# Stacked key and query parts moved by way of DRAM, in an attention kernel on eight cores

**Profiler page.** How to read it: one execution, slowest core, us unless ns; L and a number is a source line. 1 busy time by engine, 2 the same in 40 slices (tenths; PEclk the granted TensorE clock), 3 DMA queues, 4 the chain that set the end, 5 groups by cost and what they waited for, 6 DMA issues and landing times.

```text
span 118.3 us, 3750 instructions; the slowest of 8 cores (115.1 to 118.3 us)
## 1 busy us (share of the span) xinstructions
PE 85.6 (72%) x1549; PEld 48.2 (41%) x1550; DVE 70.7 (60%) x153; ACT 55.7 (47%) x117; POOL 28.5 (24%) x66
## 2 busy tenths in 40 slices
PE   6979757653009998002999898769989999998860
PEld 2223524211008776002455444434443545676640
DVE  0442796642207599100989999998999950624341
ACT  0511140424003785300457869768785877647200
POOL 7914020546600360800000200200112000008601
PEclk9995999998555899855599999999999999999998
DMA  3788982256510123132000000000000000000100
GB/s 88 103 192 180 166 100 66 55 94 94 98 21 0 39 64 103 42 92 77 0 0 6 0 6 0 6 0 6 0 6 0 6 0 6 0 6 8 44 22 22
DMA packets 7744, 5.36 MB, mean 45 GB/s; under 512 B 1300, under 2 KB 7316, under 8 KB 7716
## 3 DMA queue, kind: packets, MB, share of 16 engines
q1 hardware_dynamic: 6264, 4.51, 19.4%
q10 hardware_dynamic: 1464, 0.63, 2.8%
HBM read 2.51 MB, written 0.26 MB: 23 GB/s over the span
## 4 chain that ended last, share of the span: by engine, by line
PE 41%; DVE 15%; SPq 12%; DMA 11%; issue 9%; ACTq 6%; ACT 4%; POOLq 1%; POOL 0%; DVEq 0%
PE ps L706 13%; DVE hm L981 10%; PE ps L674 7%; SPq L387 6%; DMA qs<-qparts 6%; PE ps L622 6%; ACTq L845 6%; SPq L392 5%; DMA base<-in_rope 4%; PE ps L498 3%; PE ps L505 2%; PE ps L715 2%; PE ps L721 1%; ACT pr L884 1%; PE ps L687 1%
## 5 line engine op out<-in xcount | busy, mean ns | idle before, releaser
L884 ACT ACTIVATE pr<-ps 128x512 f32<-128x512 f32 (+3 forms) x80 | 40.3, 552 | 29.0 <-PE ps L687 22.2
L981 DVE TENSOR_REDUCE hm<-ps 128x2 f32<-128x1024 f32 (+3 forms) x32 | 31.2, 1019 | 9.3 <-PE ps L622 8.9
L622 PE MATMUL ps<-kb,qs 51*64 51x512 bf16 (+3 forms) x176 | 14.9, 362 | 15.6 <-DMA qs<-qparts 8.2
L706 PE MATMUL ps<-pr,v 128*9 128x128 f32 (+3 forms) x432 | 21.7, 310 | 0.8 <-issue 0.5
L674 PE MATMUL ps<-qs,kb 51*64 51x128 bf16 (+3 forms) x432 | 16.0, 245 | 1.8 <-ACT pr L884 1.6
L981 DVE TENSOR_REDUCE negm<-ps 128x2 f32<-128x1024 f32 (+3 forms) x16 | 12.3, 819 | 8.4 <-PE ps L629 8.3
L674 PEld LDWEIGHTS ps<-qs,kb 51*64 51x64 bf16 x432 | 9.3, 108 | 12.0 <-ACT pr L884 7.3
L622 PEld LDWEIGHTS ps<-kb,qs 51*64 51x64 bf16 x176 | 5.4, 111 | 19.2 <-issue 9.3
L706 PEld LDWEIGHTS ps<-pr,v 128*9 128x9 f32 x432 | 9.2, 90 | 6.9 <-issue 3.4
L461 POOL CAST mcut<-negm 128x8 bf16<-128x8 f32 (+1 forms) x8 | 1.5, 188 | 38.7 <-DVE negm L986 37.1
L498 PE MATMUL ps<-warm 128*128 128x512 bf16 x20 | 7.9, 573 | 1.2 <-DVE warm L946 1.2
(11 more groups left out here) (110 smaller groups left out, 110.5 us busy)
## 6 DMA issues: line engine op xcount, KB each, us to landing
kb<-kparts SPq DMA_DIRECT2D x24, 64.0 KB
rope<-in_rope SPq DMA_DIRECT2D x1, 512.0 KB, 7.8
xk<-in_x_keys SPq DMA_DIRECT2D x3, 128.0 KB, 5.3
qs<-qparts ACTq DMA_DIRECT2D x12, 32.0 KB
qs<-qparts SPq DMA_DIRECT2D x12, 32.0 KB
late<-in_late SPq DMA_DIRECT2D x1, 320.0 KB, 4.8
wqk<-in_first SPq DMA_DIRECT2D x2, 128.0 KB, 4.5
xo<-in_x_own SPq DMA_DIRECT2D x1, 256.0 KB, 8.2
```

Source lines behind the costliest of these rows:

```text
L622: mm = pe.matmul(ps[R * e:R * (e + 1), bank + c, col:col + n], lhs, rhs, start=(c, e) not in opened, stop=True, skip_group_check=True)
L706: mm = pe.matmul(ps[VQ * i:VQ * i + VC, PV_BANK, at:at + w], v[:, kt, c * PAIRS + 2 * g + e, :], pr[:, n % PR, c, col:col + w], start=(kt ...
L884: act.activation(pr[:, u % PR, c, 0:w], ps[:, S_BANK[S_AT["s", u, c] % S_RING], 0:w], ACT.Exp, scale=SCALE).then_inc(exp_done, 1)
L981: ins = dve.tensor_reduce(to[:, :, x - xs[0]], ps[:, bank:bank + 2, col:col + n], AX_X, ALU.max, negate=True)
```

**Timings so far.**

| | us |
|---|---|
| median of 3 runs (lowest to highest) | 120.66 (119.84 to 121.72) |
| profiled execution, own time | 120.39 |
| its span, slowest core (fastest core) | 118.3 (115.1) |
| busy: PE, VectorE, ScalarE, GpSimd | 85.6, 70.7, 55.7, 28.5 |

**Computes.**

```python
H = 16
HD = D // H
...
qkv = (x @ qkv_w + qkv_b).reshape(Bx, Tx, 3, H, HD).transpose(2, 0, 3, 1, 4)
q, k, v = (qkv[0], qkv[1], qkv[2])
...
q = _apply_rotary(q, rope)
k = _apply_rotary(k, rope)
scores = jnp.einsum('bhqd,bhkd->bhqk', q, k) * scale
scores = jnp.where(causal_mask, -jnp.inf, scores)
attn = jax.nn.softmax(scores, axis=-1)
out = jnp.einsum('bhqk,bhkd->bhqd', attn, v)
...
# the linear map of the second part
x_freq = jnp.fft.fft(x, axis=-1)
y_freq = jnp.einsum('bnd,do->bno', x_freq, w)
y = jnp.real(jnp.fft.ifft(y_freq, axis=-1))
return y + bias
...
x = x + _L0_attn_ref(_layernorm(x, axis=-1), L0_attn_qkv_w, L0_attn_qkv_b, L0_attn_out_w, L0_attn_out_b)
x = x + _L0_ffn_ref(_layernorm(x, axis=-1), L0_ffn_w_freq_real, L0_ffn_w_freq_imag, L0_ffn_bias)
```

**Patch.** Each cut part is stored to a DRAM scratch with one DMA for its slots (the query part 0, whose slots don't lie evenly, takes two), the part repeated by a broadcast, and one DMA for each side of a half fetches the stacked rows of all six slots back. SyncE issues all of these; ScalarE issues none of them. The keys' second half and first half lie in separate blocks of `kb`. Quad 1's low maxima too (`m3` to `m5`) are taken from fp32 queries and keys. VectorE cuts the first half of the keys, ScalarE takes the square root of the first half's variance and normalizes the second half, and the projections of the second half come later in the order. There are 15 warm-up matmuls rather than 20. The rows of the maxima are copied by ScalarE for one side and by VectorE for the other, as in the kernel before; the unused other way of copying them is gone.

```diff
-F32_BATCHES = 1
+F32_BATCHES = 2
...
-WARM_UPS = (12, 8)
+WARM_UPS = (8, 4, 3)
...
-    "x m0 m1 k0 m2 k1 q0 r0 q1 m3 m4 s0 v0 s1 m5 m6 v1 m7 m8 s2 f0 r1 m9 m10 f1 s3 f2 m11 s4 m12 s5 m13 f3 m14 r2 p0.0 r3 p0.1 m15 s6 m16 p0.2 p0.3 s7 m17 "
...
+    "m0 m1 x m2 m3 m4 r0 m5 k0 k1 m6 m7 q0 q1 v0 s0 m8 v1 m9 m10 s1 f0 r1 m11 f1 s2 f2 s3 m12 m13 s4 f3 m14 s5 m15 r2 r3 m16 s6 p0.0 p0.1 s7 m17 p0.2 p0.3 "
...
-    "r0 k0 e0.0 q0 e0.1 v0 k1 q1 e1.0 v1 e1.1 e2.0 e2.1 f0 r1 f1 e3.0 e3.1 e4.0 e4.1 e5.0 e5.1 f3 r2 r3 e6.0 e6.1 p0 e7.0 e7.1 e8.0 e8.1 e9.0 e9.1 e10.0 "
...
+    "x r0 k0 v0 q0 e0.0 e0.1 v1 k1 q1 e1.0 f0 e1.1 r1 f1 e2.0 e2.1 e3.0 e3.1 e4.0 e4.1 f3 e5.0 e5.1 r2 r3 e6.0 e6.1 e7.0 e7.1 e8.0 e8.1 e9.0 e9.1 e10.0 "
...
-        def slot_rows(slot, c):
-            return slice(R * c + PART0 + HD * slot, R * c + PART0 + HD * (slot + 1))
-
-        def k_rows(half, slot, c):
-            return kb[slot_rows(slot, c), :, half * HALF:(half + 1) * HALF], kparts[R * c:R * (c + 1), half, K_PART[slot], :]
-
-        def q_rows(half, slot, c):
-            return (qs[slot_rows(slot, c), half, :, :].rearrange("r j t -> r (j t)"), qparts[R * c:R * (c + 1), half, Q_PART[slot], :])
+        k_slots = k_scr.rearrange("h s r t -> h r s t")
+        q_flat = q_scr.rearrange("s r t -> (s r t)")
+        q_slots = q_flat.rearrange("(h s r t) -> h r s t", h=2, s=SLOTS, r=P)
+
+        def k_out_rows(half, a):
+            n = len(range(*K_SLOTS[a].indices(SLOTS)))
+            return k_slots[half][:, K_SLOTS[a], :], kparts[:, half, a].rearrange("p (o t) -> p o t", o=1).to_broadcast([P, n, HALF])
+
+        def q_out_rows(half, a, slots):
+            n = len(range(*slots.indices(SLOTS)))
+            return q_slots[half][:, slots, :], qparts[:, half, a].rearrange("p (o t) -> p o t", o=1).to_broadcast([P, n, HQ])
+
+        def k_in_rows(half, c):
+            return (kb[R * c + PART0:R * c + ROWS, half].rearrange("r j t -> r (j t)"),
+                    k_scr[half].rearrange("s (c d j) t -> c s d (j t)", c=SIDES, d=HD)[c])
+
+        def q_in_rows(half, c):
+            return (qs[R * c + PART0:R * c + ROWS, half].rearrange("r j t -> r (j t)"),
+                    q_flat.rearrange("(h s c d j t) -> h c s d (j t)", h=2, s=SLOTS, c=SIDES, d=HD, j=PAIRS)[half][c])
...
-                for j in range(0, PAIRS, HT):
-                    sp.dma_start(kb[R * c:R * c + PARTS, j:j + HT, :].rearrange("r j t -> r (j t)"), ones_in).then_inc(rows_set, 16)
+                sp.dma_start(kb[R * c:R * c + PARTS].rearrange("r h j t -> r h (j t)"),
+                             ones_in.rearrange("r (h t) -> r h t", h=1).to_broadcast([PARTS, 2, PAIRS * HALF])).then_inc(rows_set, 16)
+
+            def send_q(half, a):
+                sp.wait_ge((q_part0, q_part1, q_part2)[a], half + 1)
+                for slots in Q_SLOTS[a]:
+                    sp.dma_start(*q_out_rows(half, a, slots)).then_inc(q_sent[half], 16)
+
+            def send_k(half, a):
+                sp.wait_ge((k_part0, k_part1, k_part2)[a], half + 1)
+                sp.dma_start(*k_out_rows(half, a)).then_inc(k_sent[half], 16)
+
+            def fetch_q(half):
+                sp.wait_ge(q_sent[half], 64)
+                for c in range(SIDES):
+                    sp.dma_start(*q_in_rows(half, c)).then_inc(q_in[half], 16)
+
+            def fetch_k(half):
+                sp.wait_ge(k_sent[half], 48)
+                for c in range(SIDES):
+                    sp.dma_start(*k_in_rows(half, c)).then_inc(k_in[half], 16)
+
+            send_q(0, 0)
+            send_q(0, 1)
+            send_k(0, 0)
+            send_q(0, 2)
+            send_k(0, 1)
+            send_k(0, 2)
+            fetch_q(0)
+            fetch_k(0)
             sp.dma_start(late[:], late_in[:, 0:5]).then_inc(late_done, 16)
             sp.dma_start(dc0[:], late_in[:, 0]).then_inc(late_done, 16)
             sp.dma_start(wo, late_in[:, 5]).then_inc(late_done, 16)
             sp.dma_start(biases[:].rearrange("p j d -> p (j d)"), bias_in.to_broadcast([P, 2 * D])).then_inc(late_done, 16)
             sp.dma_start(xo[:], x_own.rearrange("(j p) d -> p j d", p=P)).then_inc(xo_in, 16)
-
             for a in range(PARTS):
-                sp.wait_ge((k_part0, k_part1, k_part2)[a], 1)
-                for slot in range(SLOTS):
-                    if K_PART[slot] == a:
-                        for c in range(SIDES):
-                            sp.dma_start(*k_rows(0, slot, c)).then_inc(k_in[0], 16)
-            for a in range(PARTS):
-                sp.wait_ge((q_part0, q_part1, q_part2)[a], 2)
-                for slot in range(SLOTS):
-                    if Q_PART[slot] == a:
-                        for c in range(SIDES):
-                            sp.dma_start(*q_rows(1, slot, c)).then_inc(q_in[1], 16)
-                sp.wait_ge((k_part0, k_part1, k_part2)[a], 2)
-                for slot in range(SLOTS):
-                    if K_PART[slot] == a:
-                        for c in range(SIDES):
-                            sp.dma_start(*k_rows(1, slot, c)).then_inc(k_in[1], 16)
+                send_k(1, a)
+                send_q(1, a)
+            fetch_q(1)
+            fetch_k(1)
...
+            def late_rows():
+                h = slice(HT, TILES)
+                pool.wait_ge(var_done, 2)
                 done(pool.tensor_scalar(rstd[:, h], mv[:, h, 1], EPS, None, ALU.add))
-                pool.tensor_tensor(rstd[:, h], rstd[:, h], minus_half[:, h], ALU.pow).then_inc(rstd_done, 1)
+                done(pool.tensor_tensor(rstd[:, h], rstd[:, h], minus_half[:, h], ALU.pow))
+                done(pool.tensor_tensor(shift[:], mv[:, h, 0], rstd[:, h], ALU.mult))
+                pool.tensor_scalar(shift[:], shift[:], -1.0, None, ALU.mult).then_inc(rstd_done, 1)
...
             rest_q(0)
+            late_rows()
             last_q(0)
-            rest_k(0)
-            last_k(0)
             cut_max(0)
...
-            x_v = x_keys.rearrange("(t p) d -> p t d", p=P)
-            act.dma_start(xk[:, 2:4, :], x_v[:, 2:4]).then_inc(x_in[1], 16)
+            act.dma_start(base[:], rope_in[0:R:PAIRS, :, 0:HALF]).then_inc(base_done, 16)
             act.dma_start(eye8[:], first_in[0:HD, 0:HD]).then_inc(eye_done, 16)
-            act.dma_start(base[:], rope_in[0:R:PAIRS, :, 0:HALF]).then_inc(base_done, 16)
             act.dma_start(ident, first_in[:, 0:D]).then_inc(ident_done, 16)
             act.dma_start(cols[:], first_in[:, 6 * D:6 * D + 5]).then_inc(cols_done, 16)
             act.wait_ge(warm_done, 1)
-            act.activation(probe[:], warm[:, 0:1], ACT.Exp)
+            act.activation(probe[:], warm[:, 0:1], ACT.Sqrt)
             act.wait_ge(eye_done, 16)
             for c in range(SIDES):
                 ins = act.copy(spread[:, c * R:(c + 1) * R].rearrange("r (d j) -> r d j", j=PAIRS),
                                eye8[:].rearrange("r (d j) -> r d j", j=1).to_broadcast([HD, HD, PAIRS]))
             ins.then_inc(spread_done, 1)
-            for j in range(2):
+            act.wait_ge(var_done, 1)
+            act.activation(rstd[:, 0:HT], mv[:, 0:HT, 1], ACT.Sqrt, bias=eps[:]).then_inc(std_done, 1)
...
-            def cut_k(half, a):
+            def cut_k(a):
                 if a == 0:
-                    act.wait_ge(k_rotated, half + 1)
-                    act.copy(kparts[:, half, 0], kprod[:, half, 0]).then_inc(k_part0, 1)
+                    act.wait_ge(k_rotated, 2)
+                    act.copy(kparts[:, 1, 0], kprod[:, 1, 0]).then_inc(k_part0, 1)
                 else:
-                    act.wait_ge(k_rested, half + 1)
-                    act.copy(kparts[:, half, 1], krest[:, half]).then_inc(k_part1, 1)
-
-            def send_q(a):
-                act.wait_ge((q_part0, q_part1, q_part2)[a], 1)
-                for slot in range(SLOTS):
-                    if Q_PART[slot] == a:
-                        for c in range(SIDES):
-                            act.dma_start(*q_rows(0, slot, c)).then_inc(q_in[0], 16)
+                    act.wait_ge(k_rested, 1)
+                    act.copy(kparts[:, 1, 1], krest[:, 1]).then_inc(k_part1, 1)
 
             def values_out(half):
                 act.wait_ge(v_projected, half + 1)
@@ -860,19 +881,23 @@
                     ins = act.copy(xbT[:], ps[:, PRE_BANK, :])
                 ins.then_inc(pre_read, 1)
 
+            rope_out(0)
+            act.wait_ge(turned0, 1)
+            act.copy(xnT[:, 0:2 * P], ps[:, XT_BANK[0], 0:2 * P]).then_inc(xnT_act, 1)
+            rope_out(1)
+            act.activation(probe[:], warm[:, 0:1], ACT.Exp)
             act.wait_ge(cols_done, 16)
-            x_out(0)
             act.copy(bvw[:], bv.to_broadcast([P, D])).then_inc(bvw_done, 1)
-            for j in range(2 * F32_BATCHES):
+            for j in range(2):
                 one_head(j)
             cut_q(0, 0)
-            send_q(0)
-            cut_k(0, 0)
-            x_out(1)
+            for j in range(2, 2 * F32_BATCHES):
```

(95 more changed lines are left out.)

65 lines of the change are left out of this document (26 added, 39 removed), and 14 rows, old and new, of tables (ACT_TEXT, PE_TEXT).

**Estimate beforehand.** The kernel was taken to wait for data, not an engine: high maxima some 10 us earlier, less 1 to 2 us given back, leaves 8 to 9 us, so 120.66 becomes 112 us, range 108 to 117.

**Outcome.** Change in run time: +6.2%.

The changed kernel takes 127.89 us (median of 4 runs, 126.83 to 128.37), the kernel before 120.31 us in the same comparison (119.84 to 121.72). The ratio is 1.062, with a 95% interval of 1.048 to 1.077: the change makes the kernel slower by 6%. In some executions of these kernels one die shows a lower granted clock and takes longer; the ratios leave those executions out, the medians do not.

A forecast was written before the change was run, and what follows sets the result against it.

The forecast's parts named there:

- The DMA issues: SyncE's 24 key and 12 query issues become 11 stores and fetches for each half; ScalarE's 12 go away.
- the low maxima of quad 1: VectorE before the first half lands: 2.42 us of reduction, now from fp32 rows, falls into idle time.
- the last store of the first half: SyncE in the front: last store of the first half's parts issued at about 23 us.
- the first half's parts in by 29 to 30 us: Front of the kernel: first half fetched by 29 to 30 us against 35.3, 5 to 6 us earlier.
- the second leg: Way of the parts through DRAM: an added leg of some 2 us, as a 128 KB store lands in 1.9 us.
- the second half's queries at 45 to 46 us: Before the high maxima: queries land at about 45 to 46 us against 55.3, from fewer SyncE issues.
- the later order of the projection: Second half's projection comes later; with added fp32 matmuls and two more masked ScalarE copies, 1 to 2 us given back.
- at a fixed distance: After the high maxima start: VectorE and PE nearly full until about 92 us, the end following unchanged.
- The strongest way to the other side: Stores queue behind table loads, each leg costs 6 to 7 us twice: high maxima from 56 us, 122 us; slower 0.05.

**Why the prediction was wrong.**

The prediction was 112 us (108 to 117), from a loss of waiting time; the kernel took 127.89 us, outside the range and on the other side of the kernel before.

**What held.** The change acts where the kernel waits for data. The DMA issues fell as counted, the low maxima of quad 1 do fill idle time of VectorE, a store of 128 KB lands in 1.9 us, and the last store of the first half goes out when it was expected (at 24 us on the slowest core, about 23 forecast).

**First step that failed: the first half's parts in by 29 to 30 us.** They came at 38.9 us on the slowest core and at about 33 us on the fastest, where the slowest core had them at 35.3 us before. The prediction let the second leg cost about 2 us, by the landing of a store; from the last store to the first matmul on fetched parts it was 14 to 15 us, where 6 to 7 us were forecast. The fetches are of another kind: with the late tables out of their way they ran at a DMA share of 0.33 to 0.35 and 93 to 132 GB/s, with the stores at 0.79 and 235 GB/s, and took 10 us for queries and keys. Their outer dimension is 6 slots. With a scratch laid out so that it is 48 rows, the second half's fetches ran at a share of 1.10 and 205 GB/s, where they had run at 0.39 and 128 GB/s. The Trainium skill's page "DMA: Bandwidth & Descriptors", section "Why a DMA increments its semaphore by 16 and not by 1", says that a DMA is spread over the largest number of engines up to 16 that divides the outer dimension of both its sides. By that 6 slots would use 6 of 16 engines, an estimated share of 0.375; this case's trace, with 0.33 to 0.39, agrees.

**Second step that failed, and the main one for the missing gain: the second half's queries at 45 to 46 us, because SyncE's 24 issues shrink to 11.** They came at 57.7 us on the slowest core. The issues had not been the only thing in the way: in the changed order PE projects the second half's queries behind two units that wait for the first fetch, ScalarE cuts them behind the values' copy, and their second part behind the first exponentials, and GpSimd must have tables that are loaded behind the fetch (it waits 4.7 us for them once the projection is put ahead). SyncE stood idle from 35 to 45 us on the slowest core. The prediction did name the later order of the projection, and gave 1 to 2 us for it together with the added fp32 work and copies. With all these steps ahead of the first fetch, in a kernel that already had the longer warm-up and the old late order, the queries were stored from 32 us on, the high maxima started at 46.0 to 48.4 us rather than 53.4 to 55.9 us, and the time fell from 122.37 to 114.01 us. That is 8.4 us below that kernel and 4.2% below the kernel before. Whether direct copies with the same steps ahead would gain as much was not run, so that the way by DRAM is needed for it is not shown.

**What the prediction left out: the warm-ups.** The change has 15 warm-up matmuls rather than 20, 8 rather than 12 of them at the start, and the prediction passed over it. Five of eight cores then ran the key projection at half rate, in 2.99 to 3.62 us, not 1.88, and their first maxima from stacked parts started at 36.9 to 39.7 us, those of the other three at 33.4 to 33.9 us. Four of the five had not yet been at full rate; the fifth had, and its granted clock then read 0.50, a fall that may have another cause. With 12 and 8 warm-ups no core of the changed kernel did so, and the kernel took 125.94 us, 1.95 us less. The gain is smaller than the 5 us between the two kinds of cores because the longer warm-up delays the front on the three cores that did without it, and because an earlier start of the high maxima was given back in part behind it. The Trainium skill's page "TensorE: Matmul & The Clock Gate", section "What's actually happening", says that the throttled clock is the default and that activity releases it; the two rates of one instruction in this trace agree.

**And the late order.** The prediction said that the end follows the start of the high maxima "at a fixed distance". It did not: from their start to the end of the last of them it was 43.0 us, not 38.2, on the slowest core. The new order brings PE to the second half's keys while their slow fetch still runs (waits of 0.5 to 2.4 us), the granted clock then reads 0.50 to 0.63 on six cores, and VectorE waits 1.3 to 3.3 us in its full stretch for values that PE has yet to make. With the kernel before's order from there on the kernel took 124.20 us, 3.7 us less; with the order of the change kept and the fetch laid out as 48 rows it took 124.74 us, 3.2 us less, and the stretch shrank to 39.6 to 40.4 us. Either takes most of this cost away: it is the order and the slow fetch together.

**The strongest way to the other side** was given as stores queued behind table loads, with high maxima no earlier than 56 us and 122 us in all. The start came true (58.4 us on the slowest core), the reason did not: the stores were not the slow leg, and the tables cost little; issued early, the kernel took 126.73 us, 1.2 us less, which is not clear of noise.

**The main cause.** The loss of 7.6 us is made of the late order on top of the slow fetch of the second half's keys (3.7 us) and the short warm-up (1.95 us), which together give 5.5 us when both are undone (122.37 us). Some 2 us are left (a ratio of 1.018 to the kernel before): there the high maxima start 1.1 us later in the median over the cores and take 1.4 us longer than in the kernel before. The way by DRAM alone in the kernel before took 122.98 us against 120.55 us, so it does not pay by itself. The gain that was forecast did not come because the second half's queries were cut behind the first fetch; with that mended the kernel took 114.01 us. Not settled is how much of that last step belongs to each of the three things moved in it, the order of projection and rotation, the four cuts on ScalarE, and the tables.

**What to carry to other kernels.**

When issues or copies are taken out in front of a wait, follow each producer of the awaited data back through its engine's order: a cut that stands behind an instruction waiting for the previous transfer keeps the new data late however few issues remain. Price the fetch of a round trip through DRAM by its own shape, its outer dimension above all, and not by the landing time of a store, and see which unit of the later work will stand waiting while it runs. And when warm-ups are taken out, compare the durations of one early matmul over all cores, since the slowest core sets the time.

**What the runs showed of the hardware.**

- The granted clock can read 1.00 while PE runs at half rate at the start of a kernel. In the changed kernel both core 3 and core 5 read 1.00 over the first 8 us, while the same four matmuls took 3.78 and 1.98 us in them; only the durations tell the half rate (1.2 against 2.4 GHz).
- Over one profiled execution of each kernel of this case, the key projection took 2.98 us or more on 25 of 40 cores after 8 warm-ups (five kernels) and on 1 of 48 after 12 (six kernels); on all others it took 1.88 us. On 23 of the 25 the granted clock read 1.00 in it; on the other two and on the one of 48 the core had already run at full rate, and the granted clock read 0.50 to 0.62. So even 12 are no guarantee.
- When the wait for the second half's keys left PE without work for 2.4 us at a granted clock of 1.00 (core 1 of the changed kernel), the clock read 0.51 in the 1.7 us of work behind it.
- With the fetches alone on the queue, a DMA share of 1.10 with 48 outer rows moved 205 GB/s, a share of 0.39 with 6 slots 128 GB/s: the share rose 2.8 times and the rate 1.6 times.
- A store of one side's 64 rows took about 0.6 to 0.9 us to issue (3.50 us for four), one of all 128 rows 0.47 us (0.94 us for two).
